# In-place tails of h, jobs of h alone, and six more tiles of down weights behind the last unit

## What was changed

Six of the late units (31, 34, 37, 39, 41 and 43) have jobs that hold h alone, and six down tiles go into three more jobs behind the last unit, eight in place of five. The last 512 columns of h are needed in the last units; for units 36, 37 and 38 they are transposed in two halves directly into hqT, without HT and HBM. The late units use two more HT buffers. All of hqT from tile 6 on is loaded in two parts, a head (2304 columns) and a tail (512), at staggered points, the tails by GpSimd. The tiles 13, 14 and 15 take the buffers of the last three jobs, each as its own job is rounded, in place of all three after the last. The first eight down steps start as soon as the first 1024 columns of down weights are there. Evacuations and the first sums of the finished steps are spread over the last jobs. (Cut: hunks that only change widths of jobs and the HT index in the store.)

```diff
@@ -752,6 +752,7 @@
     end_xb = nc.sbuf_base
     QU = [sb(f"QU{b}", [128, 2048], U16) for b in range(2)]
     QO = [sb(f"QO{b}", [128, 2048], BF16) for b in range(3)]
+    end_qo = nc.sbuf_base
     HT = [sb(f"HT{b}", [128, 1024], BF16) for b in range(2)]
     AM = [sb(f"AM{b}", [128, 128]) for b in range(2)]
     SA = [sb(f"SA{b}", [128, 128]) for b in range(2)]
@@ -761,6 +762,9 @@
     end_xq = nc.sbuf_base
     sR = [sb(f"sR{b}", [128, D]) for b in range(2)]
     assert nc.sbuf_base <= end_m
+    nc.sbuf_base = base0 + NNC * D * 2
+    HT += [sb(f"HT{b}", [128, 1024], BF16) for b in range(2, 4)]
+    assert nc.sbuf_base <= base_xb
     nc.sbuf_base = base_y
     wT = [sb(f"wT{b}", [128, 2 * NCh * 512], BF16) for b in range(3)]
     GS = [sb(f"GS{b}", [128, 1024]) for b in range(2)]
@@ -774,12 +778,13 @@
     dlow = [("d", r, c0, w) for c0, w in dblocks for r in range(4)]
     dhigh = [("d", r, c0, w) for c0, w in dblocks for r in range(4, 8)]
     dtiles = dlow + dhigh
-    rights = wtiles[LEAD:] + dtiles[:NU - len(wtiles) + LEAD]
-    left_over = dtiles[NU - len(wtiles) + LEAD:]
+    rights = dict(enumerate(wtiles[LEAD:]))
+    rights.update(zip((30, 32, 33, 35, 36, 38, 40, 42), dlow))
+    left_over = dlow[8:] + dhigh
     JOBS = [(wtiles[i], wtiles[i + 1]) for i in range(0, LEAD, 2)]
     NLEAD = len(JOBS)
     for u in range(NU):
-        JOBS.append((("h", u), rights[u]))
+        JOBS.append((("h", u), rights[u]) if u in rights else (("h", u),))
     NUJ = len(JOBS)
     JOBS += [(left_over[i], left_over[i + 1]) for i in range(0, len(left_over), 2)]
     NJ = len(JOBS)
@@ -799,7 +804,7 @@
     def width(part):
         return part[3] if part[0] == "d" else 1024
 
-    NW = [width(job[0]) + width(job[1]) for job in JOBS]
+    NW = [sum(width(part) for part in job) for job in JOBS]
     START = [(0, width(job[0])) for job in JOBS]
...
@@ -810,9 +815,17 @@
     slot_of = {what: k for k, what in enumerate(SLOTS)}
     sums_before = {u: SLOTS[slot_of[("u", u)] - 1] for u in range(NU) if SLOTS[slot_of[("u", u)] - 1][0] == "s"}
 
+    IN_PLACE = (36, 37, 38)
+    ht_of = {u: u % 2 if u < 39 else (2, 3, 1, 0, 2)[u - 39] for u in range(NU)}
+
+    def stores_before(u):
+
+        return len([v for v in range(u) if ht_of[v] == ht_of[u] and v not in IN_PLACE])
+
     def outs(q):
 
-        return sum(16 * len(JOBS[i]) for i in range(q % 3, q + 1, 3))
+        return sum(16 * (len(JOBS[i]) + (JOBS[i][0][0] == "h" and JOBS[i][0][1] in IN_PLACE))
+                   for i in range(q % 3, q + 1, 3))
 
     def landed(eng, q):
 
@@ -837,15 +850,15 @@
     bigged = sem("bigged")
     q_ready = sem("q_ready")
     q_out = [sem(f"q_out{b}") for b in range(3)]
-    hqT_out = [sem(f"hqT_out{b}") for b in range(2)]
+    hqT_out = [sem(f"hqT_out{b}") for b in range(4)]
 
     HF = D // 2
     STEPS = [(0, i) for i in range(NT)] + [(1, i) for i in reversed(range(NT))]
     NSTEP = len(STEPS)
     NSX, NFS = 4, 8
     nc.sbuf_base = base_xq
-    sL = [sb(f"sL{b}", [128, HF]) for b in range(NSX)]
-    xL = [sb(f"xL{b}", [128, HF]) for b in range(NSX)]
+    sL = [sb(f"sL{b}", [128, HF]) for b in range(4)]
+    xL = [sb(f"xL{b}", [128, HF]) for b in range(4)]
     FS = [sb(f"FS{b}", [128, HF]) for b in range(NFS)]
     assert nc.sbuf_base <= end_xq
...
@@ -857,12 +870,14 @@
     nc.sbuf_base = end_xq
     hqT[5] = sb("hqT5", [128, NF], BF16)
     assert nc.sbuf_base <= end_m
-    nc.sbuf_base = base_xb
-    hqT += [sb(f"hqT{b}", [128, NF], BF16) for b in range(13, NT)]
-    assert nc.sbuf_base <= end_xb
-
-    hA_in = [sem(f"hA_in{b}") for b in range(NT)]
-    hB_in = [sem(f"hB_in{b}") for b in range(6)]
+    LATE = {13: NJ - 3, 14: NJ - 2, 15: NJ - 1}
+    for i, q in LATE.items():
+        nc.sbuf_base = base_xb + 2048 * 4 * (q % NXB)
+        hqT.append(sb(f"hqT{i}", [128, NF], BF16))
+
+    HA = (0, 0, 1, 1, 2, 2, 3, 3, 4, 5, 5, 6, 6, 7, 8, 9)
+    hA_in = [sem(f"hA_in{b}") for b in range(10)]
+    hB_in = {i: sem(f"hB_in{i}") for i in range(3, NT // 2)}
     s_in = [sem(f"s_in{b}") for b in range(NSX)]
     x_back = [sem(f"x_back{b}") for b in range(NSX)]
...
@@ -876,23 +891,18 @@
 
     def stored(eng, v):
 
-        for k in (v - 1, v):
-            eng.wait_ge(hqT_out[k % 2], 16 * (k // 2 + 1))
+        for k in (v - 1, v) if v < 36 else (v,):
+            eng.wait_ge(hqT_out[ht_of[k]], 16 * (stores_before(k) + 1))
 
     def load_head(eng, i):
 
         stored(eng, 28 + i // 2)
-        eng.dma_start(hqT[i][:, 0:NA], hqT_d.ap()[i, :, 0:NA]).then_inc(hA_in[i], 16)
+        eng.dma_start(hqT[i][:, 0:NA], hqT_d.ap()[i, :, 0:NA]).then_inc(hA_in[HA[i]], 16)
 
     def load_tail(eng, i):
 
         stored(eng, 36 + i // 2)
-        eng.dma_start(hqT[i][:, NA:NF], hqT_d.ap()[i, :, NA:NF]).then_inc(hB_in[i], 16)
-
-    def load_whole(eng, i):
-
-        stored(eng, 36 + i // 2)
-        eng.dma_start(hqT[i][:, :], hqT_d.ap()[i, :, :]).then_inc(hA_in[i], 16)
+        eng.dma_start(hqT[i][:, NA:NF], hqT_d.ap()[i, :, NA:NF]).then_inc(hB_in[i // 2], 16)
 
     def x_load(k):
...
@@ -914,8 +924,10 @@
         sp.dma_start(out_h.ap()[128 * i:128 * (i + 1), HF * q:HF * (q + 1)], FS[k % NFS][:, :]
                      ).then_inc(y_out[k % NFS], 16)
 
-    EVACS = {NJ - 2: 4, NJ - 1: 4}
+    HEADS = {NUJ + 0: (8,), NUJ + 1: (9,), NUJ + 2: (10,), NUJ + 3: (11,), NUJ + 4: (12,)}
+    EVACS = {NUJ + 4: 4, NUJ + 5: 4, NUJ + 6: 2, NUJ + 7: 1}
     SUMS_AMID = 4
+    sums_behind = {NUJ + 4: (0, 1), NUJ + 5: (2, 3)}
 
     def sp_G():
...
@@ -950,11 +962,24 @@
                     dst = wdT[:, :].rearrange("p (n d) -> p n d", n=NNC)
                     sp.dma_start(dst[:, c0 // 128:(c0 + w) // 128, 128 * r:128 * (r + 1)], src,
                                  transpose=True).then_inc(q_out[q % 3], 16)
+                elif part[1] in IN_PLACE:
+                    u = part[1]
+                    for a in range(2):
+                        i = 2 * (u - 36) + a
+                        if i == 5:
+                            for b in range(2):
+                                sp.wait_ge(s_out[b], 16 * (NT // 2))
+                        else:
+                            sp.wait_ge(gateup_done, last_unit[4] + 1)
+                        sp.dma_start(hqT[i][:, NA:NF].rearrange("p (m t) -> p m t", m=4),
+                                     src[:, 512 * a:512 * (a + 1)], transpose=True).then_inc(q_out[q % 3], 16)
                 else:
                     u = part[1]
-                    if u >= 2:
-                        sp.wait_ge(hqT_out[u % 2], 16 * (u // 2))
-                    sp.dma_start(HT[u % 2][:, :].rearrange("p (m t) -> p m t", m=8), src,
+                    if stores_before(u):
+                        sp.wait_ge(hqT_out[ht_of[u]], 16 * stores_before(u))
+                    if ht_of[u] >= 2:
+                        sp.wait_ge(s_done, NT // 2)
+                    sp.dma_start(HT[ht_of[u]][:, :].rearrange("p (m t) -> p m t", m=8), src,
                                  transpose=True).then_inc(q_out[q % 3], 16)
 
...
@@ -971,16 +996,15 @@
             if q + NXB < NJ:
                 load(q + NXB)
             store(q)
-            if NUJ - 4 <= q < NUJ - 1:
-                u = q - NUJ + 4 + 36
-                for i in (2 * (u - 36), 2 * (u - 36) + 1):
-                    load_tail(sp, i)
-            if q == NUJ - 1:
+            if q == NUJ + 1:
                 sp.wait_ge(gateup_done, NU)
-                for k in range(NSX):
+                for k in range(4):
                     x_load(k)
+            for k in sums_behind.get(q, ()):
+                out_store(k)
         for k in range(NSTEP):
-            out_store(k)
+            if k >= SUMS_AMID:
+                out_store(k)
             if k + NSX < NSTEP:
                 x_load(k + NSX)
...
@@ -1010,15 +1034,19 @@
                                OP.mult).then_inc(hp_ready, 1)
             if u + 2 in sums_before:
                 s_stores(sums_before[u + 2][1])
-            if u >= 3:
+            if u >= 3 and u - 3 not in IN_PLACE:
                 store_h(u - 3)
         for u in range(NU - 3, NU):
             store_h(u)
+        for i in range(6, 13):
+            load_tail(pool, i)
         for b in range(2):
             pool.wait_ge(s_out[b], 16 * (NT // 2))
-        pool.wait_ge(gateup_done, NU)
         for k in range(NSX):
             s_load(k)
+        for i, q in LATE.items():
+            pool.wait_ge(rounded, q + 1)
+            load_tail(pool, i)
         for k in range(NSX, NSTEP):
             s_load(k)
...
@@ -1129,28 +1157,22 @@
                             act.wait_ge(s_out[1], 16 * (NT // 2))
                         load_head(act, i)
             if u == NU - 2:
-                act.wait_ge(gateup_done, NU)
-                load_whole(act, 6)
-                load_whole(act, 7)
-            if u == NU - 1:
-                act.wait_ge(hp_ready, 2 * NU)
-                load_whole(act, 8)
-                load_whole(act, 9)
```

(37 more changed lines are left out.)

## The computation

```python
xn = layernorm(x)                       # x: (8, 2048, 1024)
s = attn(xn, ...)                       # recurrent mixer, ends in normed @ W_o.T
def fp4_linear(x, w):                   # 4-bit quantization in blocks of 16 along the last axis
    return einsum('bsk,nk->bsn', fp4_quant_dequant(x), fp4_quant_dequant(w))
gate = fp4_linear(xn, w_gate)           # w_gate, w_up: (2816, 1024)
h = silu(gate) * fp4_linear(xn, w_up)
out = x + s * silu(fp4_linear(h, w_down))   # w_down: (1024, 2816)
```

## The kernel as it stood

| what | value |
|---|---|
| median of 3 runs | 948.68 us (945.33 to 985.83) |
| the profiled execution | 952.78 us; span 951.7 us on core 1, the slowest |
| spans of the cores | 936.9 to 951.7 us, mean granted clock 0.939 to 0.945 |
| VectorE busy | 810.7 us (85%) |
| TensorE matmuls busy | 709.7 us (75%) |
| ScalarE busy | 639.4 us (67%) |
| down product, TensorE | 704 matmuls, from 755.7 us on; 18.3 us waiting for hqT, 9.9 for ScalarE, 3.9 for wdT |
| HBM read, written | 92.37 MB, 36.70 MB |

### One profiled run, no edit

The page is one execution under the profiler, slowest core; times in us unless marked ns, Lnnn a source line. Parts: engine busy times, 40 slices in busy tenths (PEclk is TensorE's granted clock), DMA queues, the critical chain, the costliest instruction groups (busy, mean ns, idle before and its releaser), DMA issues.

```text
span 951.7 us, 11026 instructions; the slowest of 8 cores (936.9 to 951.7 us)
## 1 busy us (share of the span) xinstructions
PE 709.7 (75%) x3266; PEld 323.8 (34%) x3266; DVE 810.7 (85%) x656; ACT 639.4 (67%) x559; POOL 265.3 (28%) x263
## 2 busy tenths in 40 slices
PE   0000468677887760999999999999999893579998
PEld 0000123233333220385444444444443341234443
DVE  5899998889989898999999999999999996483442
ACT  6986987797787975587787877777777752431111
POOL 3752011222112120013443434444444430111210
PEclk9999989789988885999999999999999997799999
DMA  9994467332133078695576768686868889989993
GB/s 203 184 252 135 125 116 150 34 34 21 13 34 33 1 229 168 182 264 135 163 194 166 207 164 210 166 188 163 198 173 248 208 225 220 275 194 285 313 287 109
DMA packets 215738, 158.63 MB, mean 167 GB/s; under 512 B 179824, under 2 KB 180592, under 8 KB 215680
## 3 DMA queue, kind: packets, MB, share of 16 engines
q1 hardware_dynamic: 178736, 110.39, 48.8%
q0 software_dynamic: 34640, 36.80, 17.2%
q10 hardware_dynamic: 2304, 10.75, 3.5%
HBM read 92.37 MB, written 36.70 MB: 136 GB/s over the span
## 4 chain that ended last, share of the span: by engine, by line
DVE 44%; issue 19%; ACT 14%; PE 11%; DMA 8%; SPq 3%; DVEq 1%; ACTq 0%; POOLq 0%
DVE QO L1203 12%; DVE AM L1181 11%; PE P L1240 10%; DVE RA L1193 5%; DMA xt<-x 3%; DVE At L691 2%; DVE kmax L360 2%; ACT BE L629 2%; ACT BE L627 2%; ACT BE L631 2%; DVE Bt L671 2%; ACT RG L619 2%; DMA hqT_d<-HT 2%; DMA XB<-wd 1%; DVE SA L1187 1%
## 5 line engine op out<-in xcount | busy, mean ns | idle before, releaser
L1067 PE MATMUL P<-wT,xqT 128*128 128x512 bf16 (+1 forms) x1536 | 306.5, 361 | 11.2 <-ACT sE L1113 6.6
L1067 PEld LDWEIGHTS P<-wT,xqT 128*128 128x128 bf16 x1536 | 149.4, 98 | 168.1 <-issue 16.8
L569 PE MATMUL P<-mix_k,wk 128*128 128x512 bf16 x256 | 73.1, 456 | 152.0 <-DVE mix_k L477 109.2
L1240 PE MATMUL P<-wdT,hqT 128*128 128x512 bf16 x704 | 159.4, 390 | 33.0 <-DMA hqT<-hqT_d 18.3
L1089 ACT ACTIVATE XB<-XB,big 128x2048 f32<-128x2048 uint16 (+2 forms) x56 | 110.5, 1973 | 80.8 <-DVE XB L1195 55.7
L1181 DVE TENSOR_REDUCE AM<-XB 128x128 f32<-128x2048 f32 (+2 forms) x56 | 125.5, 2242 | 10.9 <-DMA XB<-wd 10.9
L1203 DVE SCALAR_TENSOR_TENSOR QO<-QU,SA 128x2048 bf16<-128x2048 bf16 (+2 forms) x56 | 125.9, 2247 | 9.1 <-ACT QU L1094 9.1
L1195 DVE SCALAR_TENSOR_TENSOR XB<-XB,RA 128x2048 f32<-128x2048 f32 (+2 forms) x56 | 126.2, 2254 | 5.8
L1094 ACT ACTIVATE QU<-XB,nbig 128x2048 uint16<-128x2048 f32 (+2 forms) x56 | 110.4, 1972 | 8.2
L1006 POOL TENSOR_TENSOR XB<-GS,sE 128x768 f32<-128x768 f32 x44 | 79.9, 1815 | 120.1 <-DVE QO L1203 120.1
L1240 PEld LDWEIGHTS P<-wdT,hqT 128*128 128x128 bf16 x704 | 70.0, 100 | 122.4 <-issue 44.5
(11 more groups left out here) (121 smaller groups left out, 903.8 us busy)
## 6 DMA issues: line engine op xcount, KB each, us to landing
XB<-wg SPq DMA_DIRECT2D x22, 512.0 KB, 4.0
XB<-wu SPq DMA_DIRECT2D x22, 512.0 KB, 4.2
hqT_d<-HT POOLq DMA_DIRECT2D x44, 256.0 KB, 2.9
xt<-x SPq DMA_DIRECT2D x16, 512.0 KB, 9.5
s_d<-sR POOLq DMA_DIRECT2D x16, 512.0 KB, 6.1
XB<-wd SPq DMA_DIRECT2D x16, 512.0 KB, 4.6
xL<-x SPq DMA_DIRECT2D x32, 256.0 KB, 8.5
sL<-s_d POOLq DMA_DIRECT2D x32, 256.0 KB, 7.4
```

The costliest lines, as they stand in the source:

```text
L569: last = pe.matmul(ps[:, p_off + 512 * q:p_off + 512 * (q + 1)], wch[w][c % 2][:, 128 * j:128 * (j + 1)], mix[w][:, S * j + t_off + 512 * ...
L1067: last = pe.matmul(ps[:, 1024 * g + w * a:1024 * g + w * (a + 1)], xqT[:, D * (ti + a) + 128 * j:D * (ti + a) + 128 * (j + 1)], wT[n % 3][ ...
L1240: last = pe.matmul(bank(k), hqT[i][:, 128 * n:128 * (n + 1)], wdT[:, D * n + HF * q:D * n + HF * (q + 1)], start=(n == 0), stop=(n == NNC ...
```

## Measured

The kernel after the change takes 965.0 us (median of 4 runs, 959.5 to 967.05), beside 949.53 us for the kernel before (median of 4 runs, 945.33 to 985.83). The profiled execution took 966.46 us, and its slowest core is core 6 with a span of 965.4 us.

The account below looks back on a forecast made before the run. The prediction took TensorE's down product of 704 matmuls to set the end, with some 35 us of stalls, from transfers, as the possible gain. Half of these won gave 949 - 17 = 932 us, range 915 to 953.

Parts of the forecast that it names:

- half the 35 us of stalls as won: In TensorE's down product at the kernel's end: half of some 35 us of stalls saved, 949 - 17 = 932 us.
- the sum: The forecast's reckoning for the kernel's end: 949 - 17 = 932 us; by bytes, 926 us plus the last step's tail.
- 24 us freed on VectorE: In the late units: dropping six down tiles frees about 6 x 3.9 = 24 us, most of it becoming VectorE idling.
- 55 us of jobs behind: Behind the last unit: eight jobs follow in place of five, taking about 55 us from about 762 us on.
- 48 MB in transfers: After 760 us: about 48 MB still to move, some 165 us, so 926 us plus the last step's tail.
- strongest counter-argument: Down product stretch: extra tiles and transposes delay wd and hqT, in-order waits for early sums delay last jobs; 956 us.
- the last unit could end only 3 us earlier: Late units: TensorE's own 7.07 us a unit lies directly under the 7.5 us rhythm, limiting the gain to 3 us.
- 820 without a stall: Job chain behind the last unit: its last product at 820 us if nothing stalls, where before it ended near 849.
- 266 to 309 GB/s for all 48 MB: Transfers after 760 us: this rate, mostly the higher, moves about 48 MB in some 165 us.
- The 13.9 us taken for VectorE's stall: In the kernel before, during the down product: VectorE's job chain stood 13.9 us for a load of wd.
- 4.3: Stretch behind the last unit: MB that the six moved down tiles add, with their transposes.

## Review

### Why the prediction was wrong

- **The main cause.** The change made the low down tiles late. These are the twelve tiles of down weights that the first sixteen down steps use, in three blocks of columns with four tiles each. The third block moved from the late units' jobs to the first jobs behind the last unit, and the second from units 34 to 37 to units 36, 38, 40 and 42. Each of the first eight down steps needs them to finish, and these steps hold all eight PSUM banks, so TensorE can neither finish a step nor begin a ninth. It waits 9.0 to 11.3 us for the second block and 12.1 to 29.9 us for the third, 21.2 to 40.8 us together, where it waited 0.9 to 3.9 us. Moving only the four tiles of the third block behind the last unit in the kernel before, in exchange for four others and with the same number of jobs, costs 1.98% (1.17 to 2.79), with a single wait of 40 to 56 us. Putting the old order back into the changed kernel removes the wait (0.9 or 1.0 us) and brings the ratio from 1.0165 to 1.0073; the other 0.7 point is the transfers' (below). The new order put alone into the kernel before costs 2.63%, but by the second block: that kernel starts the down product only with 2048 columns of these tiles, and TensorE waited 41 to 52 us for the eighth tile ahead of its first down matmul. That eight banks are all there are, the Trainium skill says too ("PSUM — Partial Sum Buffer", Specifications (TRN2)): eight banks per partition of 512 FP32 values each. The trace agrees: a step fills one bank of 512 columns, and TensorE stops after eight steps' 16 matmuls (125 of these 128 are in the record).
- **The step that failed.** The prediction took "half the 35 us of stalls as won", 17 us. On core 6 TensorE's waits inside the down product rose instead, from 23.7 to 52.0 us. The term that is missing is TensorE's wait for down weights, which the sum has at nothing. The prediction counted work (24 us freed on VectorE, 55 us of jobs behind, 48 MB in transfers) and treated the six tiles as a volume entering the stretch; it never asked which tiles they are and which step uses them first. Four of them are low ones and stood on TensorE's path. Its strongest counter-argument, 956 us, named other waits: late loads of raw down weights and of h, and engines that wait in order for early sums. On core 6 VectorE's wait for the raw weights did rise, from 11.3 to 23.4 us, while TensorE's wait for h fell from 14.2 to 11.2 us. But the wait for the transposed low tiles, 20 to 39 us longer from core to core, is in neither argument, and the kernel took 965.0 us.
- **The early start was right in kind.** The prediction said the last unit could end only 3 us earlier, as TensorE needs 7.07 us a unit; on core 6 it ended 5.4 us earlier (749.8 for 755.2 us), and the down product began 6.3 us earlier (749.8 for 756.1 us). That was spent at once: 48 matmuls later TensorE stood 9.1 us for h.
- **"820 without a stall" for the last product of the job chain** was a bound that was not approached: on core 6 it began at 868.0 us. VectorE stood 23.4 us for loads of wd in three waits, and SyncE was held 17.7 and 17.3 us by the transposes of two jobs, behind which the next loads are issued. ScalarE stood 17.2 us for the first down sum (10.4 to 18.4 us on the eight cores) before it could round the next job, which is the waiting in order that the counter-argument feared. It cost the end little, since TensorE waited only 2.05 us more once it had its weights at 831.2 us.
- **The transfers were neither neutral nor a plain gain.** With the order of tiles unchanged they cost 0.73% (0.29 to 1.18): TensorE then waits 21 to 37 us for h, where it waited 6 to 18 us, for the heads and tails of tiles 6 and 7 and on four cores for the heads of tiles 11 and 12. With the new order they recover 1.0 point of the 2.63% that the order costs alone; they include the start with 1024 columns, whose share is not known. GpSimd's eleven loads at once were a part of it: with nine of them held back until the last low tiles had landed, the ratio fell from 1.0165 to 1.0101.
- **The rate in the crowded stretch was overestimated.** The sum took 266 to 309 GB/s for all 48 MB. On core 6 46.4 MB followed 760 us, at a mean of 227 GB/s; from 800 to 820 us the engines moved 125 GB/s at a share of 1.11, with transposes landing after 22 us (median), while the other seven cores moved 213 to 348 GB/s in that window. With the tiles behind the last unit copied untransposed, in the same pieces, the rate from 780 to 860 us rose from 210 to 254 GB/s to 248 to 273 GB/s, and the ratio fell from 1.0165 to 1.0057. That is not the main cause: with the transposes left out of both kernels, 0.9% remain between them. The Trainium skill says ("Advanced Engine Details and Errata", X-Bar Transpose (TRN2)) that transposing DMAs are as fast as regular ones. This trace does not agree for transposes that are queued among bulk loads; the measurement decides.
- **Two terms were misread.** The 13.9 us taken for VectorE's stall is the time of one load on the chain; VectorE's own wait for it was 10.9 us. The six tiles are four of 768 columns and two of 1024, which makes 3.9 MB with their transposes, and not 4.3. Neither changes the outcome.
- **What stays open.** The parts do not add up, since each moves the others: holding GpSimd's loads back helps with the new order (1.0165 to 1.0101) and harms with the old one (1.0073 to 1.0125). Which load in the queues slows the transposes was not separated, nor how much of the waits in the changed kernel is the later place of the low tiles and how much the slow transposes.

### What to carry to other kernels

Before moving work behind a barrier, list which consumer needs each piece first: four tiles of weights in the wrong place cost 2% here at an equal amount of work, while two tiles that nobody needs soon cost 0.5%. When accumulations hold every bank, the piece that completes the first of them is on the critical path, and starting the others earlier only lengthens the wait for it. When a job is added to a chain, check everything that is scheduled by its distance from the chain's end: with one job more, ScalarE's first evacuations moved one job later, and TensorE waited 24 to 27 us for them on every core, where it waited 9 to 11 us on seven of the eight with them back in place.

### What the runs showed of the hardware

- A DMA transpose from SBUF to SBUF that shares the queues with bulk loads can take 20 us to land, and what all engines move falls while they look busy: 125 GB/s at a share of 1.11 on the worst core from 800 to 820 us. Such stretches (a share above 0.9, under 130 GB/s, in windows of 2 us) add up to 6 to 22 us from core to core, and to 0 to 4 us with the same pieces copied plainly.
- The issue of such a transpose holds its engine too. On core 6 SyncE stood 17.7 us at two of them, and the load of the next tile went out only after that, at 806.7 us. On the eight cores the longer pair of the last low tiles took 11.4 to 18.2 us, and in plain copies of the same tiles no pair took more than 4.1 us.
- The stalls cost a little clock as well. With no matmul from 801.4 to 831.2 us, the granted clock averaged 0.50 from 808 to 830 us, which is the level of 1.2 GHz, and it was 1.00, the level of 2.4 GHz, from 840 us on. The 63 matmuls from 785.5 us on took 15.9 us, where two blocks of 32 take 14.1 us at the full level, so a resumption cost some 2 us, little beside the waits. The Trainium skill ("TensorE: Matmul & The Clock Gate", Part 1: The HAM clock gate) has an idle engine at 1.2 GHz; the trace agrees.
